# Radial stage of a graph network kernel: weight buffers in PSUM, layout of the record loads, and the order of work on five engines

### Which function is being tuned?

```python
h = silu(edge_features @ W_fc1 / np.sqrt(12))      # 12 -> 100
w = h @ W_fc2 / np.sqrt(100)                       # 100 -> 192
w0, w1, w2, w3 = w[:, :64], w[:, 64:128], w[:, 128:160], w[:, 160:]
e0, e1 = h0[edge_src], h1[edge_src]                # gathered node rows, 64 and 32x3
y0, y1 = edge_attr[:, :1], edge_attr[:, 1:]
m0a = w0 * e0 * y0
m0b = w3 * einsum('eui,ei->eu', e1, y1) / sqrt(3)
m1a = (w1 * e0)[:, :, None] * y1[:, None, :]
m1b = w2[:, :, None] * (e1 * y0[:, :, None])
ns = segment_sum(concat([m0a, m0b]), edge_dst)
nv = segment_sum(concat([m1a, m1b]), edge_dst)
```

### What does the change do?

The records get a tile of their own, so that a load writes 1 KB of each partition in one piece; ScalarE copies the record's first BY = 44 columns beside the features (`place`), for TensorE to turn. The weights get two PSUM buffers of 1024 columns, and the turned tile goes from two buffers to one. Two macros' unordered records are loaded by one DMA. The order and the distance of the stages change on each engine. The waits follow from that.

```diff
-        wide, rows_g = sb("records", [P, U, G, S + REC]), sb("gathered", [P, U, G, D])
-        feat, rec, turned = wide[:, :, :, 0:S], wide[:, :, :, S:], sb("turned", [P, U, G * P])
+        wide, rows_g = sb("features", [P, U, G, S + BY]), sb("gathered", [P, U, G, D])
+        feat, rec, turned = wide[:, :, :, 0:S], sb("records", [P, U, G, REC]), sb("turned", [P, U, G * P])
...
-        T, hid, pw = [ps(f"turned{b}") for b in range(2)], ps("hidden_linear"), ps("weights", 1024)
+        T, hid, pw = ps("turning"), ps("hidden_linear"), [ps(f"weights{b}", 1024) for b in range(2)]
...
             def load2(b, i):
-                after(sp, rec2_sent[b], 16 * i)
-                sp.dma_start(rec2[:, b, :], e.pre2[:, bass.ds((U * i + b) * (REC2 + 1), REC2 + 1)])\
-                    .then_inc(rec2_loaded[b], 16)
-
-            pipeline(sp, macros, (3, load), (2, load2), (1, features), (-1, store))
+                if b % 2 == 0:
+                    after(sp, rec2_sent[b], 16 * i)
+                    after(sp, rec2_sent[b + 1], 16 * i)
+                    sp.dma_start(rec2[:, b:b + 2, :].rearrange("p k r -> p (k r)"),
+                                 e.pre2[:, bass.ds((U * i + b) * (REC2 + 1), 2 * (REC2 + 1))])\
+                        .then_inc(rec2_loaded[b // 2], 16)
+
+            pipeline(sp, macros, (4, load), (2, load2), (3, features), (-2, store))
...
-            pipeline(pool, macros, (2, gather), (0, send2))
+            pipeline(pool, macros, (3, gather), (0, send2))
...
                 dve.wait_ge(rec_loaded[b], 16 * (i + 1))
+                after(dve, T_made, U * i + (b - U + 1))
...
-                w = pw[:, :].rearrange("p (g w) -> p g w", g=G)
+                w = pw[b % 2][:, :].rearrange("p (g w) -> p g w", g=G)
...
-            pipeline(dve, macros, (2, features), (1, messages), (0, fold))
+            pipeline(dve, macros, (3, features), (1, messages), (-1, fold))
...
+            def place(b, i):
+                act.wait_ge(rec_loaded[b], 16 * (i + 1))
+                after(act, T_made, U * i + (b - U + 1))
+                nc.scalar.copy(wide[:, b, :, S:], rec[:, b, :, 0:BY]).then_inc(placed, 1)
+
...
-            pipeline(act, macros, (2, turn), (2, hidden))
+            pipeline(act, macros, (3, turn), (3, hidden), (4, place))
...
                 pe.wait_ge(feat_made, U * i + (b + 1))
-                after(pe, T_copied, U * i + (b - 1))
+                pe.wait_ge(placed, U * i + (b + 1))
+                after(pe, T_copied, U * i + b)
...
-                after(pe, mid_made, U * i + b)
+                after(pe, mid_made, U * i + (b - 1))
...
-            pipeline(pe, macros, (2, turn), (1, weights), (0, sums), (2, hidden))
+            pipeline(pe, macros, (3, turn), (2, weights), (3, hidden), (0, sums))
```

More of the change, by code:

```diff
@@ L1409, in radial_phase @@
         ft_stored = [sem(f"features_stored{b}") for b in range(U)]
-        feat_made, T_made, T_copied = sem("feat_made"), sem("T_made"), sem("T_copied")
+        feat_made, placed, T_made, T_copied = sem("feat_made"), sem("placed"), sem("T_made"), sem("T_copied")
         hid_made, hid_act, w_made = sem("hidden_made"), sem("hidden_active"), sem("weights_made")
@@ L1421, in load, with store @@
                              .rearrange("(p g) r -> p g r", p=P)).then_inc(rec_loaded[b], 16)
+            def store(b, i):
+                sp.wait_ge(folded, U * i + (b + 1))
+                sp.dma_start(e.slots0[bass.ds((U * i + b) * P, P), :], acc[:, b, :]).then_inc(stored[b], 16)
             def features(b, i):
@@ L1426, in features @@
                     .then_inc(ft_stored[b], 16)
-            def store(b, i):
-                sp.wait_ge(folded, U * i + (b + 1))
-                sp.dma_start(e.slots0[bass.ds((U * i + b) * P, P), :], acc[:, b, :]).then_inc(stored[b], 16)
             def load2(b, i):
-                after(sp, rec2_sent[b], 16 * i)
-                sp.dma_start(rec2[:, b, :], e.pre2[:, bass.ds((U * i + b) * (REC2 + 1), REC2 + 1)])\
-                    .then_inc(rec2_loaded[b], 16)
-            pipeline(sp, macros, (3, load), (2, load2), (1, features), (-1, store))
+                if b % 2 == 0:
[5 more added lines that the diff above has]
+            pipeline(sp, macros, (4, load), (2, load2), (3, features), (-2, store))
             for b in range(U):
@@ L1454, in send2 @@
             def send2(b, i):
-                pool.wait_ge(rec2_loaded[b], 16 * (i + 1))
+                pool.wait_ge(rec2_loaded[b // 2], 16 * (i + 1))
                 pool.sem_inc(pool_passed, 1)
@@ L1521, in turn @@
                 after(act, hid_made, U * i + (b - U + 1))
-                nc.scalar.copy(turned[0:108, b, :], T[b % 2][0:108, :]).then_inc(T_copied, 1)
+                nc.scalar.copy(turned[0:108, b, :], T[0:108, :]).then_inc(T_copied, 1)
             def hidden(b, i):
@@ L1535, in turn @@
                 pe.wait_ge(feat_made, U * i + (b + 1))
-                after(pe, T_copied, U * i + (b - 1))
+                pe.wait_ge(placed, U * i + (b + 1))
+                after(pe, T_copied, U * i + b)
                 pe.sem_inc(pe_passed, 1)
                 for g in range(G):
-                    last = nc.tensor.transpose(T[b % 2][0:S + BY, P * g:P * g + P], wide[:, b, g, 0:S + BY],
+                    last = nc.tensor.transpose(T[0:S + BY, P * g:P * g + P], wide[:, b, g, 0:S + BY],
                                                e.ident[:, :])
@@ L1550, in weights @@
                 pe.wait_ge(hid_act, U * i + (b + 1))
-                after(pe, mid_made, U * i + b)
+                after(pe, mid_made, U * i + (b - 1))
                 for g in range(G):
-                    last = nc.tensor.matmul(pw[:, 256 * g:256 * g + W], act_h[:, b % 2, g * P:(g + 1) * P],
+                    last = nc.tensor.matmul(pw[b % 2][:, 256 * g:256 * g + W], act_h[:, b % 2, g * P:(g + 1) * P],
                                             e.wfc2[:, :], start=True, stop=True)
```

### What does the profiler show before the change?

How to read it: one execution, slowest core, us unless ns; L and a number is a source line. 1 busy time by engine, 2 the same in 40 slices (tenths; PEclk the granted TensorE clock), 3 DMA queues, 4 the chain that set the end, 5 groups by cost and what they waited for, 6 DMA issues and landing times. The chain is left out here.

```text
span 22694.2 us, 288603 instructions
## 1 busy us (share of the span) xinstructions
PE 16550.6 (73%) x71478; PEld 10812.3 (48%) x71478; DVE 15928.7 (70%) x29314; ACT 7195.8 (32%) x22162; POOL 14392.1 (63%) x12485
## 2 busy tenths in 40 slices
PE   3000047777776899999999999987888777777766
PEld 1000034444544555555555555554555555555655
DVE  4500476666663899999999999985555456664777
ACT  0000001111111455555555555543444322222111
POOL 0777735555661688888888888876777577774000
PEclk9999998888885899999999999998999999998666
DMA  3111023333332333333333333334555544444000
GB/s 152 47 52 52 33 70 98 98 98 98 98 98 61 88 92 92 92 92 93 93 92 92 92 92 92 92 81 125 144 144 143 136 111 114 115 114 86 9 9 10
DMA packets 1677627, 2038.34 MB, mean 90 GB/s; under 512 B 738646, under 2 KB 1178186, under 8 KB 1666966
## 3 DMA queue, kind: packets, MB, share of 16 engines
q0 software_dynamic: 550672, 962.87, 18.3%
q1 hardware_dynamic: 1106630, 999.26, 13.9%
q10 hardware_dynamic: 20160, 74.11, 0.8%
HBM read 1376.36 MB, written 658.69 MB: 90 GB/s over the span
## 5 line engine op out<-in xcount | busy, mean ns | idle before, releaser
L1677 POOL DMA_INDIRECT att_from_src<-table_src,att_records x1808 | 2573.2, 1423 | 687.9 <-issue 549.8
L1677 POOL DMA_INDIRECT att_from_dst<-table_dst,att_records x1808 | 2513.0, 1390 | 550.9 <-issue 550.9
L1449 POOL DMA_INDIRECT rad_gathered<-table,rad_records x1808 | 1797.1, 994 | 1662.3 <-DMA rad_records<-records 1078.3
L662 PE MATMUL lin_total<-lin_terms,lin_same_node 128*128 128x320 f32 x7232 | 2092.7, 446 | 427.5 <-issue 280.7
L778 PE MATMUL mes_total<-mes_terms,mes_same_node 128*128 128x272 f32 x7232 | 1873.1, 416 | 639.2 <-DVE mes_terms L742 638.0
L605 POOL DMA_INDIRECT lin_gathered<-table,lin_records x1808 | 1915.5, 1059 | 607.1 <-issue 506.8
L715 POOL DMA_INDIRECT mes_terms<-h,mes_records x1808 | 1909.9, 1056 | 607.2 <-issue 524.1
L375 POOL DMA_INDIRECT records<-bucket_records,bucket_place_i x1616 | 1718.3, 1063 | 685.7 <-issue 492.2
L778 PEld LDWEIGHTS mes_total<-mes_terms,mes_same_node 128*128 128x128 f32 x7232 | 1412.5, 200 | 1099.6 <-DVE mes_terms L742 645.3
L662 PEld LDWEIGHTS lin_total<-lin_terms,lin_same_node 128*128 128x128 f32 x7232 | 1377.1, 194 | 1143.1 <-issue 531.6
L386 PE MATMUL bucket_total<-bucket_ones,bucket_counts 128*49 128x1 f32 x4 | 0.6, 225 | 2239.2 <-DVE bucket_junk L417 2239.2
(11 more groups left out here) (318 smaller groups left out, 40656.6 us busy)
## 6 DMA issues: line engine op xcount, KB each, us to landing
sums<-lin_sums SPq DMA_DIRECT2D x452, 320.0 KB
sums<-mes_sums SPq DMA_DIRECT2D x452, 272.0 KB
att_row<-features_ordered SPq DMA_DIRECT2D x452, 256.0 KB
sums<-rad_sums SPq DMA_DIRECT2D x452, 192.0 KB
features_ordered<-rad_turned SPq DMA_DIRECT2D x452, 166.0 KB
att_rbf<-features_ordered SPq DMA_DIRECT2D x452, 160.0 KB
rad_records<-records SPq DMA_DIRECT2D x452, 128.0 KB
att_records<-records SPq DMA_DIRECT2D x452, 128.0 KB
```

The lines of the kernel that those rows point to most:

```text
L662: last = nc.tensor.matmul(total[b % 2][:, k, 0:HALF], eq[:, b % 2, g, :], terms[:, b % 2, g, 2 * k:2 * k + 2, :].rearrange("p k w -> p (k ...
L1449: pool.indirect_dma_start(out=rows_g[:, b, g, :], out_offset=None, in_=e.tab0[:, :], in_offset=bass.IndirectOffsetOnAxis(ap=rec[:, b, g, S ...
L1677: pool.indirect_dma_start(out=to[:, c, g, :], out_offset=None, in_=table[:, :], in_offset=bass.IndirectOffsetOnAxis(ap=rec[:, b, g, col:co ...
```

### What were the times without the change?

| | before |
|---|---|
| median of 3 runs | 22642.25 us (22622.0 to 22646.72) |
| the profiled execution's own time | 22696.01 us |
| its span | 22694.2 us |
| busy: PE / DVE / ACT / POOL | 73% / 70% / 32% / 63% |
| granted TensorE clock, mean | 0.921 |
| radial stage | about 3080 to 6920 us of the span |

### What did the forecast say?

The prediction took one weight buffer and SyncE's slow queue to bound the radial stage at 8.50 us a macro. Saving 1.7 us in each of 452 macros, 770 us, gave 22642 - 770 = 21870 us, range 21680 to 22190 us.

### What happened to the run time?

About level: a run takes 0.27% less time than it did.

The changed kernel takes 22589.85 us (median of 18 runs, 22570.05 to 22613.15) against 22650.44 us before (18 runs, 22622.0 to 22682.75). The ratio is 0.9973 with a 95% interval of 0.9965 to 0.998: faster by 60.6 us, 0.27%, where 770 us had been forecast.

What follows compares the result with a forecast made beforehand.

Steps and rivals of the forecast that it cites:

- The wait for the weights goes away: Radial stage, VectorE before a macro's first product: two weight buffers and the turned order remove a 2.1 us wait a macro.
- The later fold: Radial stage, VectorE: folding later takes the sums out of VectorE's path; no size of its own was given.
- SyncE's queue drains too slowly and pushes back: Radial stage: sums store, issued in 0.34 us early, later holds SyncE 4.54 and 4.63 us; load starts only behind it.
- The load's four pieces a partition are why, and larger packets relieve it: Radial stage, SyncE's queue: one piece a partition instead of four, one record load instead of two, drains it faster; unsized.
- The rival on the other side, a queue limited by bytes and a load that lands late,: Radial stage: bytes limit SyncE's queue, load slack falls three macros to two; 9.0 us a macro, 22870 us; slower: 0.04.
- Three engines close together give 6.8 us a macro and 21870 us: Radial stage: VectorE 5.91, GpSimd 6.02, TensorE 6.49 us plus hand-overs leave 6.8 us a macro, 1.7 saved.

### Why was the prediction wrong?

The main cause of the measured outcome: each macro stores 83 rows of 2 KB of turned features, and that DMA paced the stage before and after the change. With the row count alone raised to 96, the changed kernel fell from 22589.85 to 21887.54 us; with 89, a prime like 83, it rose to 22808.17 us. The change touched everything around this store and not its shape, so it gained 61 us and not 770.

**The wait for the weights goes away.** Right: VectorE's idle time before its first product fell from 951.5 us to 0.0. The forecast took it for time won. 894.5 us of it came back as waiting for the record load, which had been 199.1 us. Another 214.1 us came as waiting for TensorE's sums. Removing a wait inside a macro brings VectorE sooner to the next thing that is late. The later fold had little to take away: VectorE's wait before it was 4.1 us in the whole stage before the change.

**SyncE's queue drains too slowly and pushes back.** Right as a reading: with 96 rows in the store of features the sums store holds SyncE for 0.356 us at the median. Before the change the sums store held SyncE for 4.8 us at the median, although the same issue took 0.34 us early in the stage.

**The load's four pieces a partition are why, and larger packets relieve it.** This is the step that failed. The queue's packets went from 391567 to 191281, over 3700 and 3600 us, and a macro went from 8.47 to 8.30 us. The sums store, which stalled, was a victim, and so was the load: the store of features ahead of them in the same queue was the cause, and its own issues look harmless, 0.25 to 0.27 us each in the changed kernel. The Trainium skill, in "DMA: Bandwidth & Descriptors", section "Why a DMA increments its semaphore by 16 and not by 1", says that the engines used are the largest count up to 16 dividing the slowest dimension, so one for a prime above 16. By that rule 83 and 89 rows crawl on one engine and 96 run on 16; the three measured times agree. The profile has no line for each DMA engine, so that it is one engine is inferred from them and not seen. No run took a row count that is neither a prime nor a multiple of 16. That the spreading and not the amount decided shows in the queue's own time: from 83 to 96 rows the engine time of the queue's packets rose from 23.8 to 26.4 us a macro, while the macro fell from 8.30 to 6.79 us.

**The rival on the other side, a queue limited by bytes and a load that lands late,** named the right resource and the wrong property. With 26 KB more to store in a macro, the stage moved 126 GB/s instead of 100. The load did land late, but at the same distance and with 96 rows only 158.9 of the 894.5 us of waiting for it stayed. Its slack had also been miscounted: by the waits in the two kernels it fell from two macros to one, not from three to two, since a load may start when the messages four macros back are done, and its features follow the messages two macros back before and three back after. The mean busy share of the DMA engines, 0.36, had shown none of this: a mean over 16 can hide one that is full.

**Three engines close together give 6.8 us a macro and 21870 us.** With the store on 96 rows the changed kernel took 6.79 us a macro and 21887.54 us. The sum was wrong for the limit that it assumed gone, and that its total fits so well without this limit is partly luck: two of its three terms missed in opposite directions. TensorE, put at 6.49 us and hand-overs, was busy 5.79 us a macro, since its granted clock rose from 0.88 to 0.98. GpSimd, put at 6.02 us, took 6.72 us, busy time and the gaps between its own issues, and so was the engine that filled the macro; the forecast had left out the gap before each scatter of records, 137.2 us or 0.30 us a macro before the change. VectorE, put at 5.91 us, was busy 5.81 us. The kernel before, with the same row count, took 22463.43 us, so the whole change is worth 576 us where the DMA lets it.

**What the 61 us were.** With only the load's four pieces a partition put back, and with them ScalarE's copy gone, the changed kernel took 22635.27 us, 45 us more. The likely reason, not tested by itself: a sixteenth of the load's pieces shares the engine that carries the store. SyncE's queue was busy 19.0% of an 8.43 us macro there and 17.9% of 8.30 us in the changed kernel, 0.12 us more for each engine, some 50 us over 452 macros, which is of that size.

### What carries over to other kernels?

When an issuing engine is held by a DMA that was cheap at the start of a stage, look at every transfer ahead of it in that queue, and at the row count of each before its bytes. Give stores a number of rows that 16 divides, even if some rows are waste: 13 useless rows of 2 KB a macro brought 702 us here. Before pricing an overlap of compute engines, lift the suspected transfer limit in one experiment, since a change worth 576 us shows as 61 us behind it. And ask of a sum that comes out right whether its terms did: here the clock gave TensorE 0.70 us and GpSimd took 0.70 us more.

### What did the runs show of the hardware?

- A row of 2 KB in a store with a prime number of rows costs 0.080 us (six rows in each of 452 macros, 218 us), 25 GB/s. By the 425 GB/s that the Trainium skill gives for a large load ("DMA: Bandwidth & Descriptors", section "Measured (HBM→SBUF, 128 partitions, SWDGE, issued from GpSimd)"), a sixteenth would be an estimated 27 GB/s; the measured row is close to it.
- The issue of the slow store is the cheapest one in the changed kernel: 0.249 to 0.273 us with 83 rows, 0.332 to 0.356 us with 96 (3200 to 6000 us). The hold falls mostly on a later instruction, 0.332 us at the shortest and 6.363 us at the longest for the sums store before. In the kernel before, the features store was held itself too: 0.255, 0.497 and 2.207 us at the shortest, median and longest.
- TensorE's granted clock in the stage was 0.88 before, 0.84 after and 0.98 with 96 rows. With 96 rows it ran near the 2.4 GHz level, and the same matmuls kept it busy 2615.93 instead of 3108.44 us. Why 0.84 was less than 0.88 these runs do not show: TensorE idled 641.4 us before the turning in the changed kernel and 904.8 us before the change, so longer waits there did not go with the lower clock; with 96 rows it was 444.1 us.
